# Key and value tiles of the next batch at fixed slots, in two of four attentions

### What is the reference?

```python
x = x + _L0_xattn_ref(_layernorm(x, axis=-1), ctx_1024, ctx_1024, ..., mask_1x1xSxS2_ik0)
...
def _L0_xattn_ref(q, k, v, W_q, b_q, W_k, b_k, W_v, b_v, W_o, b_o, mask):
    qh = (q @ W_q.T + b_q).reshape(Bq, Sq, H, d_k).transpose(0, 2, 1, 3)
    kh = (k @ W_k.T + b_k).reshape(Bq, Sk, H, d_k).transpose(0, 2, 1, 3)
    vh = (v @ W_v.T + b_v).reshape(Bq, Sk, H, d_k).transpose(0, 2, 1, 3)
    scores = jnp.einsum('bhqd,bhkd->bhqk', qh, kh) / math.sqrt(d_k)
    scores = jnp.where(mask == 0, jnp.float32(-jnp.inf), scores)
    attn = jax.nn.softmax(scores, axis=-1)
    context = jnp.einsum('bhqk,bhkd->bhqd', attn, vh)
    context = context.transpose(0, 2, 1, 3).reshape(Bq, Sq, D)
    return context @ W_o.T + b_o
```

### What does the change do?

For the attentions with heads of 16 each key tile gets slot 2 + 2 x its number as the earliest slot (2 and 4), and each value tile slot 10 + 2 x its number (10, 12 and 14). By `spread` they then lie exactly there: the first key tile moves from slot 1 to 2, the value tiles from 9, 11 and 13 to 10, 12 and 14. In slot 14 the last value tile stands ahead of the transpose of the layer norm. The second key tile stays in slot 4, and the lower half of the first key tile's rounding follows it from slot 2 to 3. Nothing else of the work is changed.

```diff
--- before.py
+++ after.py
@@ -314,6 +314,10 @@
                         items += q + k
                 else:
                     q, k, post = [], [], []
+                if self.stack:
+                    k = [(step, cost, w + 2 + 2 * step[3]) for step, cost, _ in k]
+                    items = q + k
+                    post = [(step, cost, w + 10 + 2 * step[3]) for step, cost, _ in post]
                 if b:
                     done = self.late(b - 1, w + pv_lag)
                     cut = done.index((("stats", b - 1), 0, w + pv_lag)) + 1
```

### What did one profiled run look like?

How to read it: one execution, slowest core, us unless ns; L and a number is a source line. 1 busy time by engine, 2 the same in 40 slices (tenths; PEclk the granted TensorE clock), 3 DMA queues, 4 the chain that set the end, 5 groups by cost and what they waited for, 6 DMA issues and landing times.

```text
span 2330.0 us, 46633 instructions
## 1 busy us (share of the span) xinstructions
PE 2183.6 (94%) x16038; PEld 1760.9 (76%) x16038; DVE 1278.2 (55%) x3563; ACT 1068.5 (46%) x2929; POOL 448.3 (19%) x478
## 2 busy tenths in 40 slices
PE   8999998999988899999999999999959979999998
PEld 6888886677766677678888888888746757888888
DVE  6777773222245522456556556555542237777766
ACT  5777772222223222244444444444402227787863
POOL 3112201111144254200000000000014422121150
PEclk9999998999999899999999999999969989999999
DMA  8776646222255322110000000001231257777601
GB/s 210 188 193 181 171 122 257 91 91 88 71 154 187 124 66 69 47 42 11 19 20 22 12 8 19 12 8 48 95 113 58 65 139 177 185 188 187 170 19 32
DMA packets 154867, 230.65 MB, mean 99 GB/s; under 512 B 66608, under 2 KB 127488, under 8 KB 152336
## 3 DMA queue, kind: packets, MB, share of 16 engines
q1 hardware_dynamic: 142160, 196.07, 29.4%
q0 software_dynamic: 10656, 29.37, 4.0%
q10 hardware_dynamic: 1824, 2.23, 0.3%
HBM read 176.36 MB, written 51.25 MB: 98 GB/s over the span
## 4 chain that ended last, share of the span: by engine, by line
PE 81%; DVE 8%; issue 5%; ACT 2%; DMA 2%; SPq 1%; POOL 1%; ACTq 0%; DVEq 0%; POOLq 0%
PE bank L2008 9%; PE bank L1153 9%; PE bank L1184 7%; PE bank L2041 6%; PE bank L1039 6%; PE bank L1035 6%; PE bank L2073 6%; PE bank L1079 4%; PE bank L1138 4%; PE bank L1024 4%; PE bank L2058 3%; PE bank L1131 3%; PE bank L1052 3%; PE bank L1049 2%; PE bank L2394 2%
## 5 line engine op out<-in xcount | busy, mean ns | idle before, releaser
L1153 PE MATMUL bank<-ident,arena 112*125 112x112 f32 x2352 | 377.1, 278 | 4.7 <-DVE arena L1391 0.3
L1153 PEld LDWEIGHTS bank<-ident,arena 112*125 112x125 f32 x2352 | 337.3, 189 | 42.5 <-issue 14.8
L1424 ACT ACTIVATE arena<-arena,mx 112x375 f32<-112x375 f32 x512 | 309.8, 606 | 114.0 <-DVE mx L1370 112.3
L1370 DVE CUSTOM_DVE_ANT_0 arena<-bank,maskf 112x375 f32<-112x375 f32 x512 | 270.8, 540 | 101.1 <-PE bank L1131 95.5
L1424 ACT ACTIVATE arena<-bank,mx 112x375 f32<-112x375 f32 x272 | 154.8, 573 | 182.7 <-DVE mx L1382 155.4
L2008 PE MATMUL bank<-arena 128*128 x532 | 229.9, 555 | 2.2 <-ACT arena L2134 2.1
L1391 DVE COPY arena<-bank 125x336 f32<-125x336 f32 x448 | 214.1, 501 | 17.3 <-PE bank L1153 17.3
L1131 PE MATMUL bank<-kS,qS 128*112 128x376 f32 x512 | 201.9, 395 | 17.3 <-DMA qS<-query_halves 13.9
L1184 PE MATMUL bank<-arena 125*32 125x112 f32 (+1 forms) x4608 | 202.7, 265 | 3.1 <-DVE arena L1391 2.9
L1184 PEld LDWEIGHTS bank<-arena 125*32 125x32 f32 (+1 forms) x4608 | 144.6, 118 | 50.0 <-issue 32.7
L2041 PE MATMUL bank<-arena 128*128 (+1 forms) x672 | 167.1, 380 | 0.0
(11 more groups left out here) (266 smaller groups left out, 3675.7 us busy)
## 6 DMA issues: line engine op xcount, KB each, us to landing
kS<-key_halves SPq DMA_DIRECT2D x256, 188.0 KB, 3.7
key_halves<-arena SPq DMA_DIRECT2D x64, 376.0 KB, 4.3
arena<-in_ctxT SPq DMA_DIRECT2D x62, 376.0 KB, 4.7
arena<-in_f_out SPq DMA_DIRECT2D x21, 768.0 KB, 4.4
qS<-query_halves SPq DMA_DIRECT2D x252, 56.0 KB, 2.2
arena<-in_f_up SPq DMA_DIRECT2D x4, 2816.0 KB, 19.8
arena<-results SPq DMA_DIRECT2D x38, 224.0 KB, 5.2
query_halves<-arena SPq DMA_DIRECT2D x32, 224.0 KB, 3.8
```

The source lines that it names most:

```text
L1153: m = pe.transpose(bank[2 + g % 2][0:KT, k * S:(k + 1) * S], pr[:, g % t.NR, k * KT:(k + 1) * KT], ident[0:S, 0:S])
L1370: dve.tensor_tensor_reduce(sm[:, g % 2, :], bank[g % 2][0:S, 0:SK], maskf[:, :], -t.a["scale"], 3e38, ALU.add, ALU.min, mx[:, g % t.NR:g % ...
L1424: act.activation(pr[:, g % t.NR, :], src, ACT.Exp, bias=mx[:, g % t.NR:g % t.NR + 1], scale=-1.0, accum_out=row_sum(t, b)[:, h:h + 1]).the ...
```

### How long did it take before?

| | |
|---|---|
| median of 3 executions | 2339.44 us (2334.91 to 2343.13) |
| profiled execution | 2331.9 us, span 2330.0 us |
| PE busy | 2183.6 us (94%) |
| DVE busy | 1278.2 us (55%) |
| ACT busy | 1068.5 us (46%) |
| POOL busy | 448.3 us (19%) |
| chain that ended last | PE 81%, DVE 8%, issue 5% |

### What happened to the run time?

The edit hardly moved the run time (-0.49%).

| | before | after |
|---|---|---|
| median of 6 executions each | 2340.36 us (2334.91 to 2343.13) | 2325.05 us (2323.39 to 2333.24) |
| ratio to before, 95% interval | | 0.9951 (0.9934 to 0.9967) |
| span of the profiled execution | 2330.0 us | 2321.6 us |

The change makes the kernel 0.49% faster, 11.5 us by the ratio; this is clear of the noise. The two medians lie further apart, 15.3 us (0.65%), just inside the far end of the interval. The profiled execution of before (2331.9 us) was quicker than all six of the table, so the two spans differ by less, 8.4 us.

The account below looks back on a forecast made before the run. TensorE was taken to bound both attentions, leaving only its idle time to win, about 2.5 to 4.2 us in 60. Row-norm waits (5.6 us) and more even work (1 to 2 us) gave -7 us: 2332 us, range 2321 to 2342.

Parts of the forecast that it names:

- The row-norm wait: First attention, slots 13 and 14: seven TensorE waits each shrink by about 0.8 us, 5.6 us in all, at most 7.8.
- The waits for the summed heads: Between slots 5 and 7: TensorE's waits of 5.4 us in 13 stay as they are.
- Evener work: Both attentions: value tiles apart from the value sums even out VectorE's and ScalarE's work, a guessed 1 to 2 us.
- The fourth attention: No row-norm wait here, as ScalarE evicts value tiles; only a share of the 1 to 2 us from more even work.
- The way to the other side: Later last value tile delays ScalarE or VectorE for next scores, 0.3 us in 28 batches, about 2348 us; slower 0.11.

### Why was the prediction right in direction and range, and where its steps missed?

The kernel took 2325.05 us where 2332 was forecast: 0.49% faster (0.33% to 0.66%) instead of 0.3%. The main cause is the order of TensorE's work. Before, the first key tile and two of the three value tiles of the next batch ran in the same slot as the value sums. This made VectorE late, and TensorE stalled for it in two ways. In every second batch of the first attention it waited 0.77 us for a row norm that VectorE did only behind the eviction of a value tile. And two or three slots behind such a full slot it paused by some 0.40 us for VectorE's copy of an earlier turn or for an earlier masked maximum: VectorE had stood without scores during the full slot, or had the eviction in between. With the new order and the transfers that stack the keys cut to one row of each 32, the kernel was 23.3 us faster than with the old order and the same light transfers (2302.0 against 2325.3; 22.6 us by the ratios). With full transfers 11.5 us by the ratio was left, 15.3 by the medians. That the total came near the forecast of 7 us is in part luck: the gain of the order was forecast too small, and a loss of 8 to 11 us to late key transfers was not forecast at all.

**The row-norm wait: right.** The prediction read that TensorE waits 0.76 us in every second batch of the first attention, since VectorE evicts the last value tile first, and that moving this tile to the next slot takes the wait away. All seven waits went (5.4 us to none); forecast were 5.6 us. With the last value tile moved alone, 1.6 us in seven were left. But 7.8 us in seven batches was misread: it was six such waits in that stretch and one of 3.2 us behind the last batch, which stays. The waits for the summed heads were forecast to stay, and did: 5.4 us in 13 before, 4.7 us in 13 after.

**Evener work: the term that was too small.** The prediction gave the spreading of tiles 1 to 2 us, a guess within TensorE's idle time, which it took for all that the change can win. In the slot times it was 0.40 us in slots 1 to 4 of every batch, for the key tile (28 x 0.40 = 11 us), and 0.40 us in slot 15 of every odd batch of the first attention, for the last value tile. The key tiles moved alone, which the prediction took as neutral, made the kernel 0.21% faster (0.07% to 0.35%), some 4.9 us, with all row-norm waits still there and waits for keys up from 1.0 to 11.5 us; the value tiles moved alone made it 0.34% faster (0.21% to 0.48%). The bound was the wrong one: such pauses do not stand as idle time. In the profile before, the turn of slot 4 (the transposes of one head's probabilities) started 0.51 us after the score where 0.25 was usual, with nothing listed as idle beside it, since the modelled ends of the matmuls cover it. It started 0.14 us after VectorE had copied the turn that held its bank, while its own probabilities had been ready for about 2 us. Between the two orders with light transfers, TensorE's listed idle time fell by only 0.8 us in 560, where over 20 us were gained. What shows such pauses is the start-to-start time of a repeated instruction, or the number of matmuls in a stretch: 591 before and 623 after in the same 60 us of the fourth attention, at nearly the same busy time.

**The fourth attention: forecast as a small gain, in fact none that can be measured.** With the change in the first attention alone the kernel was 0.54% faster (0.36% to 0.72%), as much as with both. With light key transfers the new order did shorten the fourth attention, by 6.8 us (293.0 to 286.2, one profiled execution each). Two things worked against this gain. First, the second value tile had stood ahead of the transpose of the incoming rows in slot 12 and now stands behind it. That transpose waits for rows that VectorE finishes only as a long GpSimd operation ends; with one tile of 0.8 us less to do before it, TensorE waited 1.19 instead of 0.48 us, 8.4 us instead of 4.1 over seven batches. With only the last value tile moved this wait stayed at 4.0 us. Before, and then after; the second line of L849 is the later one of the two operations that stand together in the line above it:

```profile
2110.80 1.44 DVE L845 TENSOR_SCALAR arena<-x,mv,rstd 112x256 f32<-112x256 f32 x2
...
2112.38 0.57 PE L1088 MATMUL bank<-ident,arena 112*128 112x112 f32 x4 [0.48 <-DVE arena L845]
```
```profile
2102.89 1.78 POOL L793 TENSOR_TENSOR context_halves<-arena,context_halves 128x752 fp32r<-128x752 f32 x1
...
2103.02 2.13 DVE L849 TENSOR_SCALAR arena<-x,mv,rstd 112x256 f32<-112x256 f32 x2
...
2104.74 0.40 DVE L849 TENSOR_SCALAR arena<-x,mv,rstd 112x256 f32<-112x256 f32 x1
...
2105.29 0.58 PE L1092 MATMUL bank<-ident,arena 112*128 112x112 f32 x4 [1.19 <-DVE arena L849]
```

Second, late key transfers: the scores' waits for keys in this attention rose from 1.0 to 7.2 us.

**The way to the other side: the cost was real, the place was wrong.** As the strongest way to a slower kernel the prediction named late work on ScalarE or VectorE, 0.3 us a batch. What came late was the stack of keys for the next batch, the transfers that copy its keys to where its scores read them. The transfer queue walks a chain for each batch (spill the queries and the first keys, wait for them, eight transfers for queries, four for keys, spill the other keys, wait, four more). Before the change the last of these was issued 19.8 us after the first score of the batch in the first attention and 21.7 us in the fourth (medians of 13 batches), where a batch lasts 19 to 21. A shorter batch runs into it: after the change it was 22.1 and 22.6 us, and with light key transfers 18.1 to 18.4 in either order. The waits of the scores for keys rose from 1.0 to 12.8 us in the two attentions. The longest after the change (issues on the transfer queue, then the score):

```profile
117.03 1.86 SPq L1564 DMA_DIRECT2D kS<-key_halves  x4
...
123.28 0.42 PE L1135 MATMUL bank<-kS,qS 128*112 128x376 f32 x1 [3.23 <-DMA kS<-key_halves]
```

With light key transfers there was no such wait in either order. That the transfers take back a third to a half is shown; how it splits between the length of the queue's chain and the load of the transfer engines (0.68 to 0.71 busy, 0.35 to 0.39 with light ones) was not taken apart.

### What carries over to other kernels?

Where one engine feeds a pipeline of others in order, put its long side jobs into different slots, and count what a clump costs by the start-to-start times of a repeated instruction, not by idle time. Then look at what the engines behind it do in their own order: here it was VectorE, with time to spare on average, that was late for two or three slots. Moving a job changes what stands between any producer and its consumer: check each pair that it crosses, the one it helps and the one it harms. When compute gets shorter, look at how late the transfer queue already is in each period; its lag is the next limit, and here it took a third to a half of the gain.

### What did the runs show of the hardware that was not expected?

A wait for keys cost more than its length. After the wait of 3.23 us TensorE's granted clock was 0.50 (1.2 instead of 2.4 GHz) for some microseconds, and that batch took 26.2 us where its like took 20.1. The stretches behind the wait:

```profile
119.00:122.00 3.00, 1.05 (x10) 0.88 (x8) 1.62 (x6) 1.72 (x5) 0.72 (x1) 1.00 1.02 218
...
125.00:128.00 3.00, 3.00 (x17) 2.80 (x16) 0.69 (x4) 0.69 (x4) 0.00 (x0) 0.50 0.92 201
128.00:131.00 3.00, 3.00 (x32) 2.67 (x32) 1.85 (x9) 1.42 (x4) 0.00 (x0) 0.53 0.94 215
```

A wait of 2.68 us in the fourth attention, which ended at 2086.75 us, was followed by the low clock too:

```profile
2087.00:2090.00 3.00, 3.00 (x14) 3.00 (x15) 0.95 (x3) 1.28 (x4) 0.00 (x0) 0.50 0.42 106
```

After waits of 1.44 and 1.85 us in the same kernel the clock stayed at 1.00. With only the last value tile moved it was 0.50 behind waits of 1.76 and 1.81 us, and with only the key tiles moved it was 1.00 behind one of 2.12 us. So the length of a single wait does not tell by itself whether the clock falls. The Trainium skill, in "TensorE: Matmul & The Clock Gate", section "HAM oscillation — how this bites in real kernels", describes a matmul loop whose waits for transfers let the clock fall to half, so that the work behind each starts slow. This trace agrees: of the 6.1 us by which the batch was longer, 3.2 us were the wait itself, and the other 2.9 us are about what 6 us of work at half the clock (125 to 131 us) add, by estimate.

VectorE's two operations that normalise the incoming rows in the fourth attention, 0.41 us each in the median of the kernel, took 1.31 to 2.13 us together while GpSimd ran a two-input operation of 1.8 us. In the 14 pairs before and after the change the second began 0.07 to 0.08 us after that operation had ended (as 2102.89 + 1.78 = 2104.67, start 2104.74). The cause of this was not tested.
